# Attention and mixture of experts in one pipeline: side work of a step placed in other steps

**Trace summary.** One profiled execution on the slowest core, in us unless ns is written; L12 is line 12 of the kernel. 1 busy time (PEld: TensorE's weight loads), 2 busy tenths in 40 slices (PEclk: granted clock), 3 DMA queues, 4 the chain that ended last, 5 costly groups with the idle time before them and its releaser, 6 DMA issues.

```text
span 3481.6 us, 62128 instructions
## 1 busy us (share of the span) xinstructions
PE 3115.8 (89%) x19184; PEld 1628.1 (47%) x19184; DVE 2411.1 (69%) x7450; ACT 2014.9 (58%) x4953; POOL 1036.9 (30%) x1241
## 2 busy tenths in 40 slices
PE   2699998989899998998989999898999999989898
PEld 1354544435355454444446455453444545544343
DVE  3577777776776677777776776777767677677765
ACT  1366665555566566555566656655555666555655
POOL 2315133151422314223151331514223151331512
PEclk9799999999999999999999999999999999999999
DMA  7636444263554636345365553626436364452632
GB/s 207 176 113 197 128 152 136 83 188 98 167 166 124 189 100 190 105 118 170 85 187 148 160 159 104 191 80 170 133 114 191 114 194 131 146 141 79 190 98 77
DMA packets 310088, 496.18 MB, mean 143 GB/s; under 512 B 52992, under 2 KB 221184, under 8 KB 309248
## 3 DMA queue, kind: packets, MB, share of 16 engines
q1 hardware_dynamic: 276128, 417.56, 41.2%
q0 software_dynamic: 24576, 67.14, 6.4%
q10 hardware_dynamic: 9056, 7.49, 1.0%
HBM read 344.42 MB, written 152.84 MB: 143 GB/s over the span
## 4 chain that ended last, share of the span: by engine, by line
PE 68%; DVE 15%; issue 5%; DMA 5%; POOL 2%; ACT 2%; ACTq 2%; SPq 0%; DVEq 0%; POOLq 0%
PE po L1067 13%; PE pmx L1017 11%; PE pst L1002 10%; PE pst L1051 8%; PE pmx L1135 6%; DVE rmax L778 4%; PE pst L1036 4%; DMA yk<-y_slots,slot 3%; PE pst L1146 3%; PE pmx L1104 3%; DVE pmx L782 3%; PE pst L1025 3%; PE pmx L1101 2%; PE pmx L1085 2%; PE pst L1073 2%
## 5 line engine op out<-in xcount | busy, mean ns | idle before, releaser
L638 ACT ACTIVATE probs<-pst 128x512 f32<-128x512 f32 (+3 forms) x3072 | 1413.7, 495 | 791.9 <-PE pst L1002 779.6
L550 POOL TENSOR_SCALAR_AFFINE_SELECT probs<-probs 128x512 f32<-128x512 f32 x512 | 333.0, 651 | 1938.2 <-ACT probs L638 1937.6
L1017 PE MATMUL pmx<-k_first,qs 96*128 96x512 bf16 (+2 forms) x2048 | 692.5, 349 | 137.4 <-DVE rmax L782 61.3
L778 DVE TENSOR_REDUCE rmax<-pmx 128x1 f32<-128x512 f32 x1024 | 661.7, 683 | 132.6 <-PE pmx L1017 127.2
L1002 PE MATMUL pst<-qs,k_first 98*128 98x512 bf16 (+3 forms) x2048 | 695.6, 345 | 13.2 <-DMA qs<-mT 12.8
L1067 PE MATMUL po<-probs,v 128*32 128x512 f32 (+3 forms) x6144 | 673.2, 511 | 10.0 <-POOL probs L550 4.9
L782 DVE CUSTOM_DVE_ANT_0 pmx<-pmx,mask,rmax 128x128 f32<-128x128 f32 (+3 forms) x1024 | 539.1, 556 | 164.2 <-PE pmx L1017 138.8
L782 DVE CUSTOM_DVE_ANT_0 pmx<-pmx,mask 128x128 f32<-128x128 f32 (+3 forms) x1024 | 484.9, 512 | 151.3 <-PE pmx L1017 149.5
L1017 PEld LDWEIGHTS pmx<-k_first,qs 96*128 96x128 bf16 x2048 | 200.9, 99 | 434.5 <-DVE rmax L782 132.7
L1017 PE MATMUL pmx<-k_second,qs 96*128 96x128 bf16 (+3 forms) x1024 | 306.0, 302 | 17.0 <-DVE rmax L782 5.6
L1002 PE MATMUL pst<-qs,k_second 98*128 98x512 bf16 (+3 forms) x1024 | 299.1, 301 | 0.0
(11 more groups left out here) (113 smaller groups left out, 3613.3 us busy)
## 6 DMA issues: line engine op xcount, KB each, us to landing
wt<-w_tiles SPq DMA_DIRECT2D x184, 513.0 KB
qk_parts<-parts SPq DMA_DIRECT2D x256, 192.0 KB, 3.0
xg<-x_slots SPq DMA_DIRECT2D x368, 128.0 KB
y_slots<-ys SPq DMA_DIRECT2D x368, 128.0 KB
wt<-w_tiles SPq DMA_DIRECT2D x184, 256.0 KB
qs<-qk_parts SPq DMA_DIRECT2D x128, 192.0 KB, 4.1
qs<-qk_parts SPq DMA_DIRECT2D x128, 128.0 KB, 4.0
k_first<-qk_parts SPq DMA_DIRECT2D x64, 192.0 KB, 3.8
```

The source lines that it names most:

```text
L550: pool.affine_select(out=tri, in_=tri, compare_op=ALU.is_ge, fill=0.0, base=0, pattern=[[0, GH], [1, P]], channel_multiplier=-1).then_inc( ...
L638: act.activation(probs[:, u % 2, j, 0:w], ps[:, 0:w], ACT.Exp, scale=DH ** -0.5).then_inc(st_read, 1)
L778: dve.tensor_reduce(rmax0[:, col:col + 1], src, AX_X, ALU.max).then_inc(mx_read, 1)
L1017: pe.matmul(bk[:, 0:b - a], qs[0:STACK, n % NG, j, t % HT * P:(t % HT + 1) * P], keys[0:STACK, j, 0:b - a], start=True, stop=True).then_in ...
```

**Starting point.**

- time, median of 3 runs: 3475.19 us (3471.86 to 3481.3)
- profiled execution: its own time, its span: 3483.37 us, 3481.6 us
- busy over the span: TensorE 89%, VectorE 69%, ScalarE 58%, GpSimd 30%
- TensorE busy, 0 to 40 / 40 to 80 / 80 to 120 / 120 to 160 us: 1.94 / 15.85 / 14.32 / 30.88 us
- TensorE busy, 800 to 1200 / 2000 to 2400 us: 371.93 / 368.09 us
- granted clock of TensorE, 80 to 120 / 2000 to 2400 us: 0.68 / 0.98 of full speed
- chain that ended last: TensorE 68%, VectorE 15%, issue 5%, DMA 5%

**Reference program.**

```python
x = L0_attn_x
xn = _layernorm(x, axis=-1)
x = x + _L0_attn_ref(xn, Wq, Wk, Wv, Wo) + _L0_ffn_ref(xn, W_gate, b_gate, W1, b1, W2, b2)
xn = _layernorm(x, axis=-1)
x = x + _L1_attn_ref(xn, Wq, Wk, Wv, Wo, bo) + _L1_ffn_ref(xn, We, be, Wg, bg)
...
# experts, layer 0 (layer 1: softmax gates, one matrix per expert)
topk_val, topk_idx = jax.lax.top_k(xf @ W_gate + b_gate, 2)
h = relu(einsum('nd,edh->neh', xf, W1) + b1)
y = einsum('neh,ehd->ned', h, W2) + b2
```

**Modification.** The places of much of the side work move to other steps, most of the projections and turned sets among them. On TensorE the side work of a step comes after the maxima's third piece and ahead of the scores' third, turned sets come after the third score, expert results ahead of the fourth; turns of the row maxima go to the end of the step, ahead of `attend`, and their load is issued one step later. VectorE's split of the maxima takes two operations, not four. The combine comes three steps behind its gather, not two. ScalarE issues the copies that pack the expert weights one expert per step (layer 0 from step -40, layer 1 from step 4), and the second layer's attention weights in step 1, not all ahead of its first step. The clearing of the token slots reads one zeroed tile instead of `probs`. Constants are set up with fewer waits.

```diff
-STATS = {0: (-43, -42), 1: (-39, -38)}
-DEVIATIONS = {0: -41, 1: -37}
-NORMALISE = {0: (-40, -39), 1: (-36, -35)}
-XT = {(0, 0): -38, (0, 1): -37, (1, 0): -34, (1, 1): -33}
-VALUES = (-36, -35, -34, -33, -32, -31, -30, -29)
-GATES = -28
+STATS = {0: (-46, -45), 1: (-40, -39)}
+DEVIATIONS = {0: -44, 1: -38}
+NORMALISE = {0: (-43, -42), 1: (-37, -36)}
+XT = {(0, 0): -41, (0, 1): -40, (1, 0): -35, (1, 1): -34}
+VALUES = (-39, -38, -37, -36, -33, -32, -31, -30)
+GATES = -29
...
-SCATTER = tuple(-20 + a // 2 for a in range(NPICK))
-PROJ = {(0, 0): -27, (0, 1): -25, (0, 2): -23, (0, 3): -21, (1, 0): -19, (1, 1): -17, (1, 2): -15, (1, 3): -13}
+SCATTER = tuple(-21 + a // 2 for a in range(NPICK))
+PROJ = {(0, 0): -28, (0, 1): -26, (0, 2): -20, (0, 3): -18, (1, 0): -12, (1, 1): -10, (1, 2): -4, (1, 3): -2}
...
-LOAD_K = (-19, -15, -8, 0, -8, 0, 24, 32)
-TILE0 = -9
+LOAD_K = (-19, -15, -8, 0, -6, 1, 24, 32)
+TILE0 = -11
...
-COMBINE = tuple(a + 2 for a in GATHER)
-OT = (18, 50)
-Y = (20, 22, 51, 52)
-STORE = (48, 53)
-LOAD_X = (-46, -41)
+COMBINE = tuple(a + 3 for a in GATHER)
+OT = (17, 49)
+Y = (21, 29, 50, 51)
+STORE = (46, 52)
+LOAD_X = (-48, -42)
 END = max(STORE) + 1
+
+PACK0, ATTENTION1, ORDER, PACK1 = -40, 1, (-35, 10), 4
...
-                for n, q in at_step(g, TURN):
+                for n, q in at_step(g - 1, TURN):
                     load_maxima(q, n)
...
             for c in range(2):
-                for a, b in ((0, NTILE // 2), (NTILE // 2, NTILE)):
-                    sp.dma_start(xg_dram[c].rearrange("(p r) d -> p r d", p=P)[:, a:b],
-                                 probs[:].rearrange("p a h t -> p (a h t)")[:, 0:(b - a) * D].rearrange(
-                                     "p (r d) -> p r d", d=D)).then_inc(slots_clear, 16)
+                sp.dma_start(xg_dram[c].rearrange("(p r) d -> p r d", p=P),
+                             ys[:, 0].unsqueeze(1).broadcast_to([P, NTILE, D])).then_inc(slots_clear, 16)
...
-            load_experts(0)
-            load(wqk_raw[1][:, 0], A["wk"][1].rearrange("(k p) n -> p k n", p=P), w_attn[1])
...
-            load_experts(1)
...
+            act.wait_ge(consts, 1)
+            act.activation(scratch[:], half[:, 0:1], ACT.Exp)
             for g in PROGRAM:
                 step(g)
+                if 0 <= g - PACK0 < E:
+                    pack_expert(0, g - PACK0)
+                if g == ATTENTION1:
+                    load_attention()
+                if 0 <= g - PACK1 < E:
+                    pack_expert(1, g - PACK1)
...
-                link(dve.tensor_scalar(mrest[:], rmax[:, n % 2], -1.0, None, ALU.mult))
-                link(dve.tensor_copy(mparts[:, 0:m], mrest[:]))
-                link(dve.tensor_tensor(mrest[:], mrest[:], mparts[:, 0:m], ALU.subtract))
-                dve.tensor_copy(mparts[:, m:2 * m], mrest[:]).then_inc(msplit_ready, 1)
+                link(dve.tensor_scalar(mparts[:, 0:m], rmax[:, n % 2], -1.0, None, ALU.mult))
+                dve.scalar_tensor_tensor(out=mparts[:, m:2 * m], in0=rmax[:, n % 2], scalar=-1.0, in1=mparts[:, 0:m],
+                                         op0=ALU.mult, op1=ALU.subtract).then_inc(msplit_ready, 1)
...
                     if m == 1:
-                        for n, q in turns:
-                            turn_maxima(q, n)
                         for c in range(CH):
...
-                        for (c, n), q in at_step(g, PROJ):
-                            split_projection(q, c, n)
-                        for b, q in at_step(g, Y):
-                            add_attention(q, b)
+                        for a, q in at_step(g, COMBINE):
+                            combine(q, a)
...
                     if m == 2:
-                        for a, q in at_step(g, COMBINE):
-                            combine(q, a)
-                for q, n in set_ended(g):
-                    attention_output(q, n)
+                        for (c, n), q in at_step(g, PROJ):
+                            split_projection(q, c, n)
+                        for b, q in at_step(g, Y):
+                            add_attention(q, b)
+                        for q, n in set_ended(g):
+                            attention_output(q, n)
+                for n, q in at_step(g, TURN):
+                    turn_maxima(q, n)
...
                     for piece in work[j:j + 1]:
                         maxima(*piece)
-                    if unit(g):
-                        scores(*unit(g), j)
-                    if j == 0 and tile_hidden(g):
-                        hidden(*tile_hidden(g))
-                    if j == 1:
-                        for n, q in at_step(g, TURN):
-                            turn_maxima(q, n)
+                    if j == 2:
                         for (c, k), q in at_step(g, XT):
                             turn_x(q, c, k)
...
-                    if j == 2 and tile_out(g):
+                    if j == 3 and tile_out(g):
                         expert_out(*tile_out(g))
+                    if unit(g):
+                        scores(*unit(g), j)
+                    if j == 0 and tile_hidden(g):
+                        hidden(*tile_hidden(g))
+                    if j == 2:
+                        for q, n in set_ended(g):
+                            turn_set(q, n)
+                for n, q in at_step(g, TURN):
+                    turn_maxima(q, n)
                 if unit(g - 1):
                     attend(*unit(g - 1))
-                for q, n in set_ended(g):
-                    turn_set(q, n)
```

More of the change, by code:

```diff
@@ L181, in uses @@
                 mx["max", q, n, k] = len(mx)
-            if unit(g):
-                st["unit", *unit(g), j] = len(st)
-            if j == 0 and tile_hidden(g):
-                st["hidden", *tile_hidden(g)] = len(st)
-            if j == 1:
-                for n, q in turns:
-                    mx["turn", q, n] = len(mx)
+            if j == 2:
                 for (c, k), q in at_step(g, XT):
@@ L196, in uses @@
                     mx["y", q, b] = len(mx)
-            if j == 2 and tile_out(g):
+            if j == 3 and tile_out(g):
                 st["out", *tile_out(g)] = len(st)
-        for q, n in set_ended(g):
-            mx["set", q, n] = len(mx)
+            if unit(g):
+                st["unit", *unit(g), j] = len(st)
+            if j == 0 and tile_hidden(g):
+                st["hidden", *tile_hidden(g)] = len(st)
+            if j == 2:
+                for q, n in set_ended(g):
+                    mx["set", q, n] = len(mx)
+        for n, q in turns:
+            mx["turn", q, n] = len(mx)
         for c, q in at_step(g, OT):
@@ L246, in attention_moe_kernel @@
         attn = sb("attn", [P, KD, BANK])
-        wqk_raw = [m[:].rearrange("p a b -> p (a b)").rearrange("p (m k n) -> p m k n", m=2, k=KD) for m in (attn, otok)]
-        gateT = sb("gateT", [P, 2, T])
+        wqk_raw = [m[:].rearrange("p a b -> p (a b)").rearrange("p (m k n) -> p m k n", m=2, k=KD) for m in (otok, attn)]
+        gateT = sb("gateT", [GR, 2, T])
         mask = sb("mask", [P, BANK], BF16)
@@ L259, in attention_moe_kernel @@
         rmax0 = sb("rmax0", [P, GH * HT])
-        mrest = sb("mrest", [P, GH * HT])
+        scratch = sb("scratch", [P, 1])
         mparts = sb("mparts", [P, MROWS * GH * HT], BF16)
@@ L344, in attention_moe_kernel @@
         waits_passed = sem("waits_passed")
-        mask_clear = sem("mask_clear")
         k_ones = sem("k_ones")
@@ L527, in scatter @@
                 if a == 0:
-                    pool.wait_ge(slots_clear, 2 * 2 * 16)
+                    pool.wait_ge(slots_clear, 2 * 16)
                     pool.wait_ge(slots_ready, q + 1)
@@ L571, in _ @@
             pool.memset(half[:], -0.5)
-            pool.memset(mask[:], 0.0).then_inc(mask_clear, 1)
+            pool.memset(ys[:, 0], 0.0).then_inc(cleared, 1)
             for m in (ident, identb):
@@ L578, in _ @@
                                pattern=[[-1, P]], channel_multiplier=1).then_inc(consts, 1)
-            pool.memset(probs[:], 0.0).then_inc(cleared, 1)
-            for m in (v, gateT, gate, earlier, before):
+            for b in range(2):
+                pool.memset(v[:, b, :, H * VW:VROW], 0.0)
+                sums_col = v[:, b, :, 0:H * VW].rearrange("p t (h d) -> p t h d", d=VW)[:, :, :, DH:VW]
+                pool.memset(sums_col, 1.0)
+            for m in (mask, gate, earlier, before):
@@ L581, in _ @@
                 link(pool.memset(m[:], 0.0))
-            pool.wait_ge(mask_clear, 1)
             tri = mask[:, BANK - P:BANK]
[L584 to L599, removed]
+            pool.affine_select(out=tri, in_=tri, compare_op=ALU.is_ge, fill=LOWEST, base=0,
+                               pattern=[[-1, P]], channel_multiplier=1)
+            pool.affine_select(out=earlier[:], in_=earlier[:], compare_op=ALU.is_ge, fill=1.0, base=0,
+                               pattern=[[-1, E], [1, E]], channel_multiplier=0)
@@ new lines, in _ @@
```

(59 more changed lines are left out.)

**Forecast.** The prediction took TensorE, busy in about 92% of every 400 us stretch, to bound the steady part; 3475 - 20 - 70 - 50 + 45 = 3380 us, range 3300 to 3455 us.

**After the run.** Run time went up by 1.5%.

The changed kernel took 3526.64 us (median of 8 runs, 3513.55 to 3542.12), the kernel before 3475.46 us beside it (10 runs). The ratio is 1.0147, 95% interval 1.0125 to 1.0169: slower by 1.5%.

The account below looks back on a forecast made before the run.

Parts of the forecast that it names:

- search for lateness: Check for loads arriving late: only the turned maxima's load, issued a step later, 0.7 us on each of 64 sets.
- Split maxima asked for at the end of the step: Steady part: TensorE waits 79.1 us for VectorE's split maxima; asking at the step's end should take off 70 us.
- Row maxima and the gather: Row-maxima waits, 66.9 and 47.8 us: a third step behind the gather and projections in other steps take off 50 us.
- Turned maxima later: Turn half a step later, load a step later, two steps before the scores: 45 us lost over 64 sets.
- The ramp: At the start, TensorE waits 39.2 us for the first xnT; spreading ScalarE's weight copies over steps takes 20 us off.
- The way to end slower that the prediction named: Maxima load holds TensorE about 2.5 us in each of 64 sets, 160 us, leaving about 3495 us; slower had 0.12.

**Why the prediction was wrong.**

It gave 3380 us and a faster kernel; the changed kernel took 3527 us against 3475 us. The gains that it counted are there, and two costs that it did not see are larger.

**The main cause is the order of issue on SyncE.** The projections moved to steps such that the stores of their parts fall into the steps whose key and query loads are needed two steps later, and in a step the stores were issued ahead of the loads. Four stores took 2.9 us to issue, the loads behind them came that much later, and TensorE stood still for 44.1 us (loads of the fourth set of heads, 16.0 us before) and 40.2 us (k_second, the keys of the second half of a batch, no such wait before). Behind these waits its clock fell to 1.2 GHz, for 9.5 us in step 2 of a layer-0 pass, the step behind the first of the two waits. With nothing changed but the loads issued ahead of the stores, the kernel took 3361.6 us, 165 us less, and was faster than the one before by over 3%. In the traces of the two, some 88 us of the difference is idle time of TensorE and 48 us shorter busy time.

**The second cost is the bias product on 16 rows instead of 128.** The change also cuts the product that adds the bias in the output projection from 128 rows to the first 16, those behind being zero; the diff above leaves this out. With 128 rows put back alone the changed kernel took 3449.2 us, 77 us less. Of these, 35 us are the product's own price: with the loads already ahead of the stores the same edit gave 3361.6 - 3326.1 us. That agrees with 0.58 us in each of 64 output projections (step 29 of a layer-0 pass, which has one, lasts 6.00 instead of 6.58 us), 37 us. The other 42 us come only together with the wait: behind it, the step with the 16-row products ran 9.5 us at 1.2 GHz in a layer-0 pass, with 128 rows 2.4 us. Why the 16-row product takes longer at full clock stays open. The page TensorEngine Tiling (Array Packing) of the Trainium skill says, under Key Properties, that a change of tiling mode drains TensorE. The longer matmuls with wo beside the 16-row product, 1.13 against 1.03 us for four, agree with that, but no run here shows the drain by itself, nor that a product on 16 rows is another mode.

**The step of the prediction that failed** is the search for lateness. It asked of one load only, that of the turned maxima, whether it would come late, and let projections in other steps count as a gain. It did not follow what each pair of projections triggers two steps on, which is four DMA issues in the queue that also carries the critical loads: 165 us that its sum has at nothing. The bias product was in the change and was put at nothing too, without a reason; it cost 35 us by itself, 77 us with the waits in front of it.

**The terms that it did count**, as the waits show them; no run takes them one by one:

- Split maxima asked for at the end of the step: 70 us expected; TensorE's wait went from 79.1 to 0.2 us. Right.
- Row maxima and the gather: 50 us expected. The waits in front of maxima fell from 114.7 to 22.8 us, while those in front of projections rose from 2.9 to 32.4 us, so some 62 us were won. VectorE's wait for the gather fell from 86.6 to 14.7 us. Right in kind and nearly in size.
- Turned maxima later: 45 us of loss expected; the wait for them went from 12.8 to 33.6 us, 21 us. Right in kind, at half the size.
- The ramp: 20 us expected; the first exponential came at 133.4 instead of 143.7 us, 10 us. The end gave 6.5 us of it back, from the last unit's first exponential to the end of the span, 25.9 us instead of 19.4 us.
- Not seen: 36.1 us in front of turned sets, 0.7 us before, which ScalarE's copy now reaches just late; and TensorE's wait for the tokens of the experts (xg), 46.1 us against 12.7 us, of which 23.7 us is one wait in the ramp. Both stay with the loads first (36.8 and 38.6 us).

**The way to end slower that the prediction named**, the load of the maxima holding TensorE by 2.5 us in 64 sets, did not occur: they waited 33.6 us in all, 35 times. It was the right kind of mechanism, a load issued too late for a narrow margin, on other loads.

**With both costs out**, the loads ahead of the stores and the bias product on 128 rows, the kernel took 3326.1 us, ratio 0.9563, 149 us better than before where the sum said 95 us. Passes (first and last left out) tell it too: a layer-0 pass took 213.9 us before, 220.4 us changed and 208.0 us with the loads first, a layer-1 pass 207.1, 202.7 and 198.2 us. Most of the harm sat in the layer-0 passes, where most of the long stretches at 1.2 GHz were.

**What to carry to other kernels.**

When work moves to another step, follow all that it triggers, and in which queue's order: list for each step what the issuing engine sends, and put the loads that are needed soonest ahead of stores that nobody waits for. A wait of 2.5 to 3.5 us on TensorE cost more than itself here, because the clock was down behind it. A product on fewer rows is not a cheaper product when it stands between products on all rows: time it there.

**What the runs showed of the hardware.**

- A 16-row f32 product among 128-row ones made a pair of output tiles 0.58 us longer at full clock, though it loads and reads an eighth of the rows. Its median matmul was 449 ns in the changed kernel, against 379 ns on 128 rows before.
- In step 2 of the layer-0 passes, after waits of 2.4 to 3.4 us, the time at 1.2 GHz was 9.5 us a pass with 16-row products behind the wait and 2.4 us with 128-row ones. In the layer-1 passes of the changed kernel, with the 16-row products too but waits of 1.5 to 2.1 us, the clock fell there in one of eight. In step 34, with other matmuls behind a wait of 3.54 us, the granted clock was 0.67:

```profile
1135.20:1140.30 5.10, 5.10 (x26) 2.40 (x25) 2.49 (x10) 2.97 (x7) 0.00 (x0) 0.67 0.39 121
```

- The page TensorE: Matmul & The Clock Gate of the Trainium skill describes, under HAM oscillation, a kernel whose clock falls anew at every DMA wait. Step 2 of the layer-0 passes of the changed kernel agrees, with the clock down in all eight; the layer-1 passes, with one in eight, do not.
- Three loads of k_second issued right behind four stores took 2.78 us to issue in the rows shown, against 1.32 us ahead of them. Over the 30 such groups of the changed kernel the median was 2.05 us, and 1.30 us for the 48 behind a weight load with the loads first.
